# Widening a node table: rows copied from memory to memory in an early stage, one appended value a row written in a later stage

## The edit

The rows of x go to the first 64 columns of `x_ext` by copies from memory to memory, 49 of them with up to 2048 rows of 256 bytes each, issued by SyncE in the counting stage beside the fills of the record table. The placing stage no longer loads or stores rows of x; SyncE writes the factors from SBUF straight into column 64 of `x_ext`, 1000 values of 4 bytes for each DMA and 100 DMAs. The tile `wide`, its semaphores and ScalarE's copies of the factor are gone. A row of `x_ext` is 65 values wide instead of 66, and so is what the edge pass gathers.

```diff
@@ -62,6 +62,7 @@
 ZERO_ROW = NPOS
 REC = 408 * P
 REC_W = 17
+X_FILLS, XROWS = 2 * 24, 2048
 EXT = C + 2
 KN = 8
 NCH = NC // KN
@@ -134,7 +135,7 @@
     d.dst_hi_rows = dram("dst_hi_rows", [ET * P], FP32)
     d.rec = dram("rec", [REC, EXT], FP32)
 
-    d.x_ext = dram("x_ext", [N + 1, EXT], FP32)
+    d.x_ext = dram("x_ext", [N + 1, C + 1], FP32)
     d.nd = dram("nd", [N + 1, 4], FP32)
 
     d.x1 = dram("x1", [NPOS + P, C], FP32)
@@ -202,7 +203,7 @@
         rec0 = sb("rec0", [P, REC_W, EXT])
 
         init = sem("init")
-        fills, rec_filled = sem("fills"), sem("rec_filled")
+        fills, rec_filled, x_filled = sem("fills"), sem("rec_filled"), sem("x_filled")
         const_ready, ids_ready, ids_blank = sem("const_ready"), sem("ids_ready"), sem("ids_blank")
         rows_ready, rows_stored = sem("rows_ready"), sem("rows_stored")
         tr_done, tr_free, keys_ready = sem("tr_done"), sem("tr_free"), sem("keys_ready")
@@ -399,7 +400,7 @@
                     fetch(0, s)
                 act.wait_ge(init, 3)
                 act.dma_start(d.nd[N:N + 1, :], nd_pad[:]).then_inc(fills, 16)
-                act.dma_start(d.x_ext[N:N + 1, :], zeros[0:1, 0:EXT]).then_inc(fills, 16)
+                act.dma_start(d.x_ext[N:N + 1, :], zeros[0:1, 0:C + 1]).then_inc(fills, 16)
                 act.dma_start(d.x1[ROUNDS * 1024:, :].rearrange("(p r) f -> p (r f)", p=P),
                               zeros[:, 0:TAIL_W // 2]).then_inc(fills, 16)
                 for t in d.tab:
@@ -416,9 +417,13 @@
 
                 parts = d.rec.rearrange("(p a r) f -> p a (r f)", p=P, r=REC_W)
                 sp.wait_ge(init, 3)
+                sp.dma_start(d.x_ext[X_FILLS * XROWS:N, 0:C], d.x[X_FILLS * XROWS:N, :]).then_inc(x_filled, 16)
                 with sp.Fori(0, REC // P // REC_W) as c:
                     done, = settle(sp, k, c)
                     sp.wait_ge(kept[0], done)
+                    for half in range(2):
+                        at = ds(c * (2 * XROWS) + half * XROWS, XROWS)
+                        sp.dma_start(d.x_ext[at, 0:C], d.x[at, :]).then_inc(x_filled, 16)
                     sp.dma_start(parts[:, ds(c, 1), :], rec0[:].rearrange("p r f -> p (r f)").unsqueeze(1)
                                  ).then_inc(rec_filled, 16)
 
@@ -578,6 +583,7 @@
                         load(i, s)
                 sp.wait_ge(rec_filled, REC // P // REC_W * 16)
                 sp.wait_ge(fills, n_fills)
+                sp.wait_ge(x_filled, (X_FILLS + 1) * 16)
 
             @block.tensor
             def _(pe):
@@ -685,8 +691,8 @@
         rec_ready, scattered, based = two("rec_ready"), two("scattered"), two("based")
         seeded, high_ready, low_left = sem("seeded"), two("high_ready"), two("low_left")
         lch, nch = sem("lch"), sem("nch")
-        wide_in, wide_ready, wide_stored = two("wide_in"), two("wide_ready"), two("wide_stored")
-        wide_blank, last_ready, nd_ready, nd_stored = sem("wide_blank"), sem("last_ready"), sem("nd_ready"), sem("nd_stored")
+        D_stored = two("D_stored")
+        last_ready, nd_ready, nd_stored = sem("last_ready"), sem("nd_ready"), sem("nd_stored")
         with ExitStack() as inner:
             isb = lambda name, shape, dt=FP32: inner.enter_context(nc.sbuf_tensor(name, shape, dt))
             hibc, srcbc = isb("hibc", [P, 2, GPOS]), isb("srcbc", [P, 2, GPOS])
@@ -703,7 +709,6 @@
             at, rank, base = isb("at", [P, 2, 4]), isb("rank", [P, 2, 4]), isb("base", [P, 2, 4])
             pos = isb("pos", [P, 2, 4], U32)
             rec = isb("rec_sb", [P, 2, 4, EXT])
-            wide = isb("wide", [NP, 2, KN, EXT])
             nd_all = isb("nd_all", [NP, NC, 4])
             tps = [inner.enter_context(nc.psum_tensor(f"tps{s}", [NP, 2, BANK], FP32)) for s in range(2)]
             gps = [inner.enter_context(nc.psum_tensor(f"gps{j}", [P, BANK], FP32)) for j in range(4)]
@@ -712,19 +717,12 @@
 
             @block.sync
             def _(sp):
-                by_column = (d.x.rearrange("(p c) f -> p c f", c=NC), d.x_ext[0:N, :].rearrange("(p c) f -> p c f", c=NC))
-
-                def widen(i, s):
-                    before, = settle(sp, k, i * 32)
-                    sp.wait_ge(wide_stored[s], before)
+                D_column = d.x_ext[0:N, C:C + 1].rearrange("(p c) f -> p c f", c=NC)
+
+                def factor(i, s):
                     cols = ds(i * (2 * KN) + s * KN, KN)
-                    node_dma(sp, wide_in[s], lambda a, b: wide[a:b, s, :, 0:C], lambda a, b: by_column[0][a:b, cols, :])
-
-                def widened(i, s):
-                    again, = settle(sp, k, i + 1)
-                    sp.wait_ge(wide_ready[s], again)
-                    cols = ds(i * (2 * KN) + s * KN, KN)
-                    node_dma(sp, wide_stored[s], lambda a, b: by_column[1][a:b, cols, :], lambda a, b: wide[a:b, s])
+                    with nc.allow_non_contiguous_dma(reason="one value of each row"):
+                        sp.dma_start(D_column[:, cols, :], k.D[:, cols].unsqueeze(2)).then_inc(D_stored[s], 16)
 
                 def rows(i, s):
                     before, twice = settle(sp, k, i, i * 2)
@@ -736,24 +734,18 @@
 
                 for s in range(2):
                     rows(0, s)
-                sp.wait_ge(wide_blank, 1)
-                for s in range(2):
-                    widen(0, s)
                 with sp.Fori(0, LAST) as i:
                     for s in range(2):
                         rows(i + 1, s)
-                        widened(i, s)
-                        widen(i + 1, s)
+                        factor(i, s)
                 for s in range(2):
-                    widened(LAST, s)
-                    widen(LAST + 1, s)
-                for s in range(2):
-                    widened(LAST + 1, s)
+                    factor(LAST, s)
+                    factor(LAST + 1, s)
                 sp.wait_ge(nd_ready, 1)
                 sp.dma_start(d.nd[0:N, :].rearrange("(p c) f -> p (c f)", c=NC), nd_all[:].rearrange("p c f -> p (c f)")
                              ).then_inc(nd_stored, 16)
                 for s in range(2):
-                    sp.wait_ge(wide_stored[s], (EB // 2 + 1) * 32)
+                    sp.wait_ge(D_stored[s], (EB // 2 + 1) * 16)
                 sp.wait_ge(nd_stored, 16)
 
             @block.vector
@@ -876,15 +868,10 @@
                     act.wait_ge(added[s], i)
                     act.activation(hiT[:, s], dist[:], ACT.Relu, bias=1.0, scale=-1.0).then_inc(hiT_ready[s], 1)
 
-                def factor(i, s):
-                    act.wait_ge(wide_in[s], i * 32 + 32)
-                    act.activation(wide[:, s, :, C], k.D[:, ds(i * (2 * KN) + s * KN, KN)], ACT.Copy).then_inc(wide_ready[s], 1)
-
                 def records(i, s):
                     act.wait_ge(scattered[s], i * 64)
                     act.activation(rec[:, s, :, 0:C], edge_x[:, ds(i + s * (EB // 2), 1)]
                                    .rearrange("p a j c -> p (a j) c"), ACT.Copy)
-                    factor(i, s)
                     act.activation(rec[:, s, :, C:EXT], recs[:, ds(i * 4 + s * (ET // 2), 4), :], ACT.Copy
                                    ).then_inc(rec_ready[s], 1)
 
@@ -915,13 +902,10 @@
                 records(LAST, 0)
                 high(0, LAST + 1)
                 records(LAST, 1)
-                for s in range(2):
-                    factor(LAST + 1, s)
 
             @block.gpsimd
             def _(pool):
                 link = Chain(pool, nch)
-                pool.memset(wide[:, :, :, C:EXT], 0.0).then_inc(wide_blank, 1)
                 pool.tensor_copy(nd_all[:, :, 0], k.D[:])
                 pool.tensor_tensor(nd_all[:, :, 3], k.D[:], k.D[:], ALU.mult)
                 pool.wait_ge(last_ready, 1)
@@ -998,7 +982,7 @@
         at = sb("at", [P, NS, GT, 2], U32)
         goes_on, ends = sb("goes_on", [P, NS, GT]), sb("ends", [P, NS, GT])
         nd = sb("nd", [P, NS, GT, 4])
-        pair = sb("pair", [P, NS, GT, C + EXT])
+        pair = sb("pair", [P, NS, GT, 2 * C + 1])
         chunk = sb("chunk", [NP, NS, KN, C])
         st = sb("st", [P, NS, 2 * GT + KN, 6])
         total, delta, both, M2, std, rstd, shift = (
@@ -1081,7 +1065,7 @@
                     ).then_inc(nd_in[s], 16)
                 for j in range(GT):
                     pool.indirect_dma_start(
-                        out=pair[:, s, j, C:C + EXT], out_offset=None, in_=d.x_ext,
+                        out=pair[:, s, j, C:2 * C + 1], out_offset=None, in_=d.x_ext,
                         in_offset=bass.IndirectOffsetOnAxis(ap=at[:, s, j, 1:2], axis=0),
                     ).then_inc(src_in[s], 16)
 
```

## The program it belongs to

```python
edge_index = jnp.stack([src, dst])
x = _layernorm(x + _L0_gnn_ref(x, L0_gnn_W, L0_gnn_b, edge_index), axis=-1)
x = _layernorm(x + _L1_gnn_ref(x, edge_index, L1_gnn_W1, L1_gnn_b1, L1_gnn_W2, L1_gnn_b2), axis=-1)
...
# first layer
x_i, x_j = x[tgt], x[src]                                   # tgt, src = edge_index
h = jax.nn.relu(jnp.concatenate([x_i, x_j - x_i], axis=1) @ W + b)
return jnp.maximum(jax.ops.segment_max(h, tgt, num_segments=x.shape[0]), 0.0)
...
# second layer                                              # row, col = edge_index
deg = jax.ops.segment_sum(jnp.ones((E,), x.dtype), col, num_segments=N)
deg_inv_sqrt = jnp.where(jnp.isinf(deg ** (-0.5)), 0.0, jnp.minimum(deg ** (-0.5), DEG_CLAMP))
norm = deg_inv_sqrt[row] * deg_inv_sqrt[col]
... # coeffs: a softmax over 6 values from the mean and deviation of x
result, tx = coeffs[0] * x, x
for k in range(1, POLY_DEGREE + 1):                         # POLY_DEGREE = 5
    tx = jax.ops.segment_sum(norm[:, None] * tx[col], row, num_segments=N)
    result = result + coeffs[k] * tx
```

## The kernel as it stood

| | |
|---|---|
| time, median of 3 runs | 3949.2 us (3947.04 to 3951.19) |
| the profiled execution | 3950.47 us, span 3948.8 us |
| TensorE, VectorE, ScalarE, GpSimd busy | 53%, 71%, 50%, 64% of the span |
| moved by DMA | 439.41 MB, mean 111 GB/s |
| loads into `wide`, stores to `x_ext` | 100 of 125 partitions each (224.0 KB and 26.0 KB in, 231.0 KB and 26.8 KB out) |

### One profiled run, no edit

The page is one execution under the profiler, slowest core; times in us unless marked ns, Lnnn a source line. Parts: engine busy times, 40 slices in busy tenths (PEclk is TensorE's granted clock), DMA queues, the critical chain, the costliest instruction groups (busy, mean ns, idle before and its releaser), DMA issues. The chain is left out here.

```text
span 3948.8 us, 70841 instructions
## 1 busy us (share of the span) xinstructions
PE 2077.9 (53%) x10111; PEld 1265.2 (32%) x10111; DVE 2811.0 (71%) x12909; ACT 1992.7 (50%) x4945; POOL 2528.9 (64%) x2627
## 2 busy tenths in 40 slices
PE   7996554777777757777777865343333111111000
PEld 5774442444444434443444542111111000000000
DVE  8999999887878858887787787454555555555443
ACT  7998884656666535555555553555443212122332
POOL 5666662555555567777777774676666676776655
PEclk9999997999899968878777786555555555555555
DMA  3203442555555545555554553787555222222221
GB/s 113 90 23 86 108 106 62 160 163 160 166 159 168 159 109 117 119 119 114 120 118 113 120 119 63 184 204 184 151 149 139 56 53 56 54 55 57 60 54 42
DMA packets 775244, 439.41 MB, mean 111 GB/s; under 512 B 546657, under 2 KB 654120, under 8 KB 775085
## 3 DMA queue, kind: packets, MB, share of 16 engines
q1 hardware_dynamic: 505364, 237.54, 23.1%
q10 hardware_dynamic: 186902, 117.03, 10.2%
q0 software_dynamic: 82944, 84.52, 10.0%
HBM read 261.53 MB, written 179.97 MB: 112 GB/s over the span
## 5 line engine op out<-in xcount | busy, mean ns | idle before, releaser
L937 POOL DMA_INDIRECT rec<-rec_sb,pos x392 | 389.1, 993 | 322.6 <-issue 307.8
L1715 POOL DMA_INDIRECT out_x<-res_L,to_L x392 | 388.1, 990 | 240.2 <-ACT res_L L1744 136.9
L1078 POOL DMA_INDIRECT nd_M<-nd,at_M x400 | 395.3, 988 | 143.6 <-issue 122.5
L1083 POOL DMA_INDIRECT pair_M<-x_ext,at_M x400 | 378.1, 945 | 122.0 <-issue 122.0
L855 PE MATMUL gps<-table,hiT 125*128 125x400 bf16 x1568 | 335.9, 363 | 175.5 <-DVE picked L789 174.2
L1535 ACT ACTIVATE node_H<-node_H,mean,M2n 125x64 f32<-125x64 f32 x800 | 275.9, 427 | 283.6 <-issue 204.0
L1105 PE MATMUL back_M<-ident,sums_M 128*128 128x128 f32 x784 | 243.9, 406 | 184.9 <-issue 184.9
L1601 PE MATMUL zT_H<-ident,z_H 128*64 128x128 f32 x416 | 126.2, 407 | 317.5 <-issue 219.2
L766 DVE SCALAR_TENSOR_TENSOR eq<-srcbc,recs,mask 128x128 bf16<-128x128 f32 (+3 forms) x392 | 196.0, 553 | 132.9 <-DMA srcbc<-src_rows 132.8
L1738 ACT ACTIVATE std_L<-M_L,coef 128x2 f32<-128x2 f32 x196 | 56.7, 290 | 456.8 <-DVE M_L L1828 456.8
L1855 PE MATMUL zT_L<-ident,z_L 128*64 128x128 f32 x200 | 60.6, 407 | 416.2 <-issue 311.8
(11 more groups left out here) (301 smaller groups left out, 7141.4 us busy)
## 6 DMA issues: line engine op xcount, KB each, us to landing
tab<-far_sum_M ACTq DMA_DIRECT2D x196, 256.0 KB
hibc_f<-dst_hi_rows SPq DMA_DIRECT2D x98, 256.0 KB
hibc<-hi_rows SPq DMA_DIRECT2D x98, 256.0 KB, 3.3
srcbc<-src_rows SPq DMA_DIRECT2D x98, 256.0 KB, 4.1
x_ext<-wide SPq DMA_DIRECT2D x100, 231.0 KB
wide<-in_x SPq DMA_DIRECT2D x100, 224.0 KB
chunk_M<-in_x SPq DMA_DIRECT2D x100, 224.0 KB
node_H<-in_x ACTq DMA_DIRECT2D x100, 224.0 KB
```

The costliest lines, as they stand in the source:

```text
L937: pool.indirect_dma_start(out=d.rec, out_offset=bass.IndirectOffsetOnAxis(ap=pos[:, s, j:j + 1], axis=0), in_=rec[:, s, j, :], in_offset=N ...
L1078: pool.indirect_dma_start(out=nd[:, s, j, :], out_offset=None, in_=d.nd, in_offset=bass.IndirectOffsetOnAxis(ap=at[:, s, j, 0:1], axis=0), ...
L1083: pool.indirect_dma_start(out=pair[:, s, j, C:C + EXT], out_offset=None, in_=d.x_ext, in_offset=bass.IndirectOffsetOnAxis(ap=at[:, s, j, 1 ...
L1715: pool.indirect_dma_start(out=d.out, out_offset=bass.IndirectOffsetOnAxis(ap=to[:, s, j:j + 1], axis=0), in_=res[:, s, j, :], in_offset=No ...
```

## Measured

The kernel now needs 1.4% more time.

The changed kernel took 4005.7 us (4000.64 to 4012.64, 6 runs) against 3950.04 us before (3947.04 to 3953.05, 6 runs): a ratio of 1.0142, 95% interval 1.0129 to 1.0155. The profiled execution took 3996.04 us, with a span of 3994.3 us.

The account below looks back on a forecast made before the run. The prediction took VectorE, with the loads feeding it, to bound the placing stage. From 3949 us it took 120 us saved there and added 35 us for the counting stage: 3864 us, range 3815 to 3960 in 8 of 10 cases.

Parts of the forecast that it names:

- The price of a copied row: Counting stage: 100,000 packets of 256 bytes at the queue's mean of 28.9 ns, an estimated 181 us of all 16 engines.
- The charge for the stage: Counting stage: copies fit beside a DMA share of 0.22, but ScalarE's gathers land later; 35 us added.
- The rival named in the prediction: Counting stage: a copied row takes 70 ns, its closing barrier waits some 150 us, kernel about 3980 us; slower had chance 0.13.
- The placing stage: Id rows issued a slot ahead remove most of VectorE's 132.8 us wait; about 120 us saved, some 590 us left.
- The 4-byte writes and the edge pass: Placing stage: 100,000 factor writes, 181 us of engines, less than the traffic removed; the edge pass stays the same.

## Afterwards

### Why the prediction was wrong

The prediction was 3864 us, in a range of 3815 to 3960 us, with a chance of 0.83 of a faster kernel. The kernel became 1.4% slower, 4005.7 us.

**The main cause.** The copies from memory to memory put the gathers of the counting stage behind them, and the chain ScalarE, TensorE, VectorE stood still for these gathers. ScalarE waited 166.7 us for them, against 3.5 us before, and the stage ended 183.0 us later. That more than ate the 131 us gained in the placing stage. Two experiments show the two halves of this cause. With the gathers left out and all copies kept, the stage ended at 343.2 us instead of 508.3, and the kernel took 3837 us. And with the same copies added to the kernel before, only the pitch of the target rows (the distance between their starts) decided how bad it was: 4179 us with rows 260 bytes apart, 4009 us at 320 bytes, 3988 us at 512 bytes, beside 3957 to 3962 us without copies. Rows of 256 bytes written 260 bytes apart are what made the copies long enough to matter. Nearly all of these start and end inside a block of 64 bytes; that this, and not the narrow gap of 4 bytes, is the reason was not tested apart.

**The price of a copied row: the step that failed.** The prediction took the mean packet of the queue, 28.9 ns, and got 181 us of all 16 engines for 100,000 rows. In the changed kernel the rows took 310 us of all 16 engines by their packets, 49.7 ns a row, and the fills of the record table between them took 67 us instead of 35. The mean was not foolish in itself: with the copies added to the kernel before, the queue's mean packet took 22.4 ns at a pitch of 512 bytes and 27.8 ns at 320 bytes. But it was averaged over traffic whose targets have other layouts than rows 260 bytes apart, where the same copies brought the mean to 64.2 ns. The prediction never looked at the layout of the target. The Trainium skill, "DMA: Bandwidth & Descriptors", section "How a descriptor splits into AXI transactions", says that a transaction must start at a multiple of 256 bytes, so that a descriptor which starts elsewhere costs more beats. By that rule 320 should be dearer than 512, and the runs agree (27.8 against 22.4 ns, on two chips). It would put 260 and 320 close together, which the runs contradict (64.2 against 27.8 ns).

**The charge for the stage.** The prediction put 35 us on the counting stage because "they fit": a share of 0.22 was used, so there was room. At 320 bytes, where a packet took nearly what had been assumed (27.8 ns), the stage ended 57 us later (382.6 against 325.3) and the kernel took 47 us more than before; at 512 bytes and 22.4 ns it was 33 and 30 us. So the 35 us were of the right size, somewhat low, for the assumed price. At 49.7 ns a row that term of the sum came out at 183 us. The prediction also had the copies paced into the first half of the stage. They were not: SyncE never waited for the batches, its issuing was held up by the full queue, and the copies ran from 36 to 365 us, longer than the whole stage had taken before.

**"They fit" is not enough.** Copies into a contiguous table took only 83 us of all engines, yet the stage ended 94 us later. They came in 768 packets of 32 KB, 1709 ns each. The gathers are hidden behind no more than two slots, and those of one slot are issued on the same event as the copies. The Trainium skill, "DMA: Bandwidth & Descriptors", section "Queues, rings and completion order", says that an engine changes queues only between packets (by which it means groups of typically 9 to 17 descriptors), and that the write which signals completion lands only after all earlier writes of that engine, across its queues. The long waits of the gathers agree with both. With one copy in each iteration, the gathers of one turn had their first packet 4.6 us after their issue and their last landing 3.0 us after their last packet, against 0.4 us and 0.3 us in the kernel before: both parts grew.

**Spreading the copies out.** A first theory of mine was a backlog that better pacing would remove. It fell: with one copy in each of 48 iterations the kernel took 4062 us, because each burst of 2048 rows was issued just ahead of the gathers and they waited it out, 7.5 us. With 1024 rows behind each half iteration it took 3957 us in one run, as much as the kernel before.

**The rival named in the prediction.** It was a row that costs 70 ns and a barrier that waits some 150 us for the copies, 3980 us. The price was nearer than 28.9 ns, the place was wrong. The last row lands at 365 us, and the stage ends at 508: no one waits for the copies at the barrier, where SyncE stood 157.9 us waiting for the batches; the wait for the copies stands at the end of the stage after it. The time went earlier, to gathers that waited, and left more than half of the batches to be done with nearly idle DMA engines.

**The placing stage: right.** The prediction had 120 us saved there, from loads of id rows that SyncE no longer holds back; 131 us were saved, and VectorE's wait of 132.8 us for `srcbc` is gone. VectorE still worked 569 us, in 591 us. How much of it is the order of issue was overrated, though: with only that order changed, in the kernel before, 64 us were saved (ratio 0.9835), the placing stage was 70 us shorter, and VectorE still waited 66.2 us. The rest came from what else was removed: the traffic of x, and the wait for ScalarE's factor. These were not separated.

**The 4-byte writes and the edge pass: right in effect.** The prediction priced the 100,000 writes at 181 us of all engines and expected no delay. With the queue's other packets of 4 bytes they took 78 us, 12.1 ns each, and held up nothing that can be seen. From the placing stage on to the end the kernel is not slower than before, with rows of 65 instead of 66 values.

### What to carry to other kernels

Before work is moved to a stage because its DMA engines are idle, look at what that stage waits for: if gathers with little lookahead feed its engines, a background copy delays them by the burst that stands ahead, even where the sum of the work fits. Check in the trace, too, that waits meant to pace a stream are ever waited for; here they were not. Price a strided copy from memory to memory by the pitch of its target as well as by its packets; here 256-byte rows 260 bytes apart cost two to three times as much as the same rows 320 or 512 bytes apart. And look for waits in a queue's program order before moving any traffic: a changed order of SyncE's issues made the kernel before 1.65% faster.

### What the runs showed of the hardware that I had not expected

- 256-byte rows copied from memory to memory took 55.1 ns each into rows 260 bytes apart, 23.1 ns at 320 bytes and 17.9 ns at 512 bytes, with 100,000 rows in each (64.2, 27.8 and 22.4 ns as a mean of all packets of the queue).
- At 260 bytes a burst starts fast and then slows: in bursts of 2048 rows the first 768 took 17 to 18 ns each, the last 1024 took 70 to 77 ns. So the mean of all packets was 58.7 ns with 2048 rows at a time, but 33.4 ns with 1024. (These two ran on two chips, but alike as far as they go: the first 1024 rows of the long bursts averaged 21 ns, the rows of the short ones 22 ns.) The writes were not done sooner: from the first packet to the last landing the bursts took 8.0 and 4.5 us, 63 and 71 ns for each row of an engine, and the last write landed more than 2 us after the last packet. At 512 bytes it landed 0.4 us after it. Why the writes lag at 260 bytes is open.
- With the queue full of such rows, SyncE's issuing instructions were themselves held up, 5 to 9 us for a pair of copies, and the waits that should have paced them never came into play.
- A light stream in large packets delayed the gathers more than a heavier one in small packets: 83 us of engine time in packets of 32 KB made the stage 94 us longer, 112 us in packets of 256 bytes at a pitch of 512 only 33 us.
